# Graph network layer: six of 416 source tiles loaded row by row from SyncE instead of gathered by GpSimd

### What does this kernel compute?

```python
hsrc = h[src]                                   # 53125 x 128, row per edge
coef = w_comp[etype]                            # 53125 x 8
for b in range(8):
    msg = msg + hsrc @ weight[b] * coef[:, b][:, None]
node_repr = segment_sum(msg * norm, dst) + bias
x = layernorm(x + relu(node_repr))
# second layer
neigh = segment_sum(x[src] + edge_feat, dst)
h = relu(batchnorm(((1 + eps) * x + neigh) @ W1 + b1))
x = layernorm(x + h @ W2 + b2)
```

### Which lines change?

Six tiles (35, 99, 163, 227, 291 and 355) are no longer gathered by GpSimd. SyncE reads their source indices from DRAM into partitions 32 and 64 of a small tensor, loads sixteen of them at a time into registers, and issues one DMA of one row (512 B) for each, into one of two tiles of their own. 96 rows go out ahead of the first step, then sixteen at the end of each of 42 steps, 768 in all. TensorE waits for the rows of such a tile on a semaphore of its own. Three semaphores are merged into others (`rest_back` into `rows_back`, `x1_biased` and `centred` into one), with equal or stricter waits.

```diff
+    ROW_BURST, ROWS_AHEAD = 16, 96
+    ROW_STEPS = P // ROW_BURST
+    ROW_TILES = tuple(((k + 1) * ROW_STEPS - ROWS_AHEAD // ROW_BURST + 2) * GROUP + 3
+                      for k in range((GROUPS - 4) // ROW_STEPS))
+    assert min(ROW_TILES) >= RU * UNIT and max(ROW_TILES) < T - 1
+
+    def gathered_tiles(u):
+        return sum(t not in ROW_TILES for v in range(u % RU, u + 1, RU) for t in range(v * UNIT, (v + 1) * UNIT))
+
+    def rows_landed(k):
+        return 16 * (P * (k // 2 + 1) + (len(ROW_TILES) if k % 2 == 0 else 0))
...
-        base_row = sb("base_row", [1, GROUPS, 2, GU], I32)
+        index_rows = sb("index_rows", [P, 2 * U], I32)
+        base_row = index_rows[0:1, :].rearrange("p (g h j) -> p g h j", h=2, j=GU)
+        INDEX_TILES = 2 * U // P
+
+        def row_indices(k, lo, n):
+            row = 32 * (1 + k // INDEX_TILES)
+            lo += k % INDEX_TILES * P
+            return index_rows[row:row + 1, lo:lo + n]
...
+                def load_x_rows(first, n):
+                    k, lo = first // P, first % P
+                    if lo == 0 and k >= 2:
+                        sp.wait_ge(tiles_read, ROW_TILES[k - 2] + 1)
+                    rows = nc.values_load_multi_w_load_instructions(
+                        row_indices(k, lo, n), engines=(ENGINE.SP,), min_val=0, max_val=N - 1,
+                        skip_runtime_bounds_check_because="sources are node numbers")[1]
+                    for i, row in enumerate(rows):
+                        sp.dma_start(row_tiles[lo + i:lo + i + 1, k % 2, :], x[bass.ds(row, 1), :]).then_inc(row_in[k % 2], 16)
+
+                for k, t in enumerate(ROW_TILES):
+                    sp.dma_start(row_indices(k, 0, P), src[t * P:(t + 1) * P].rearrange("(a e) -> a e", a=1)) \
+                        .then_inc(row_in[0], 16)
                 load_attrs(0)
                 load_attrs(1)
+                sp.wait_ge(row_in[0], 16 * len(ROW_TILES))
+                for first in range(0, ROWS_AHEAD, ROW_BURST):
+                    load_x_rows(first, ROW_BURST)
                 for g in range(GROUPS):
...
                     for n in range(NRUNS):
                         if RUNS[n][5] == g:
                             load_run(n)
+                    if ROWS_AHEAD + g * ROW_BURST < len(ROW_TILES) * P:
+                        load_x_rows(ROWS_AHEAD + g * ROW_BURST, ROW_BURST)
...
                 for t in range(u * UNIT, (u + 1) * UNIT):
+                    if t in ROW_TILES:
+                        continue
                     if u >= RU:
                         pool.wait_ge(tiles_read, t - RU * UNIT + 1)
...
                 def gathered_product(u, i):
-                    nc.tensor.matmul(unit_psum(u)[:, 0:B, STARTS[i]:STARTS[i] + WIDTHS[i]],
-                                     gathered[:, (u * UNIT + i) % (RING * GROUP), 0:F],
+                    t = u * UNIT + i
+                    rows = gathered[:, t % (RING * GROUP), 0:F]
+                    if t in ROW_TILES:
+                        k = ROW_TILES.index(t)
+                        pe.wait_ge(row_in[k % 2], rows_landed(k))
+                        rows = row_tiles[:, k % 2, :]
+                    nc.tensor.matmul(unit_psum(u)[:, 0:B, STARTS[i]:STARTS[i] + WIDTHS[i]], rows,
                                      weighted_tiles(u // GU % 2, i)[:, u % GU, :, :], start=False,
                                      stop=False, skip_group_check=True).then_inc(tiles_read, 1)
...
-                    pe.wait_ge(gather_in[u % RU], (u // RU + 1) * 16 * UNIT)
+                    pe.wait_ge(gather_in[u % RU], 16 * gathered_tiles(u))
```

More of the change, by code:

```diff
@@ L277, in gnn_resnorm_kernel @@
         key_t = sb("key_t", [P, T])
-        base_row = sb("base_row", [1, GROUPS, 2, GU], I32)
+        index_rows = sb("index_rows", [P, 2 * U], I32)
+        base_row = index_rows[0:1, :].rearrange("p (g h j) -> p g h j", h=2, j=GU)
+        INDEX_TILES = 2 * U // P
+        assert len(ROW_TILES) <= 2 * INDEX_TILES
+        def row_indices(k, lo, n):
+            row = 32 * (1 + k // INDEX_TILES)
+            lo += k % INDEX_TILES * P
+            return index_rows[row:row + 1, lo:lo + n]
         extremes = sb("extremes", [1, 1])
@@ L340, in gnn_resnorm_kernel @@
         LOW = RING * GROUP * F
+        ROWS_AT = LOW_AT + KEYRING * UNIT * P // 2
+        assert ROWS_AT + 2 * F <= 26 * P
+        row_tiles = etype_hot_flat[:, ROWS_AT:ROWS_AT + 2 * F].rearrange("p (s f) -> p s f", f=F)
         W_AT = LOW + T
@@ L505, in gnn_resnorm_kernel @@
         gather_in = [sem(f"gather_in{i}") for i in range(RU)]
+        row_in = [sem(f"row_in{i}") for i in range(2)]
         attrs_in = [sem(f"attrs_in{i}") for i in range(2)]
@@ L527, in gnn_resnorm_kernel @@
         rows_back = sem("rows_back")
-        rest_back = sem("rest_back")
         res_done = sem("res_done")
@@ L571, in gnn_resnorm_kernel @@
         out_mm = sem("out_mm")
-        x1_biased = sem("x1_biased")
         rest_zeroed = sem("rest_zeroed")
-        centred = sem("centred")
+        biased_centred = sem("biased_centred")
         out_ready = sem("out_ready")
@@ L684, in load_late_rows_of_x @@
                     first, n = PARTS[LOOPED + 1]
-                    sp.dma_start(chunk_row(1, LOOPED + 1)[0:n, :], x[first:first + n, :]).then_inc(rest_back, 16)
+                    sp.dma_start(chunk_row(1, LOOPED + 1)[0:n, :], x[first:first + n, :]).then_inc(rows_back, 16)
                 def counts_of(b, first, last):
@@ L960, in _ @@
                 act.wait_ge(own_added, LOOPED + 2)
-                nc.scalar.activation(x1_t[:, :], x1_t[:, :], ACT.Identity, bias=b2_col[:, 0:1]).then_inc(x1_biased, 1)
+                nc.scalar.activation(x1_t[:, :], x1_t[:, :], ACT.Identity, bias=b2_col[:, 0:1]).then_inc(biased_centred, 1)
             def wide_slots(r):
@@ L1381, in into_out @@
                 product.then_inc(out_mm, 1)
-            pe.wait_ge(x1_biased, 1)
-            pe.wait_ge(centred, 2)
+            pe.wait_ge(biased_centred, 3)
             for p in range(7):
@@ L1612, in chunk_residual @@
                 node = chunk_row(2, k)[0:rows, 0:c * P]
[L1613 to L1616, removed]
+                dve.wait_ge(rows_back, 16 * (k + 1 if k < LOOPED else LOOPED + 2))
                 dve.wait_ge(agg_back, k + 1)
@@ L1785, in bias_x1 @@
             def bias_x1():
-                nc.vector.tensor_scalar(x1_t[:, :], x1_t[:, :], b2_col[:, 0:1], None, ALU.add).then_inc(x1_biased, 1)
+                nc.vector.tensor_scalar(x1_t[:, :], x1_t[:, :], b2_col[:, 0:1], None, ALU.add).then_inc(biased_centred, 1)
             def wide_round(r):
@@ L1871, in hidden_stats @@
                                        hidden[:, j, span(k, n)]).then_inc(bn_step, 1)
-            nc.vector.tensor_scalar(centre, ident[:, :], -1.0 / F, None, ALU.add).then_inc(centred, 1)
+            nc.vector.tensor_scalar(centre, ident[:, :], -1.0 / F, None, ALU.add).then_inc(biased_centred, 1)
             link(nc.vector.tensor_reduce(w2_sum[:, :], w2_sb, AX_X, ALU.add))
             nc.vector.scalar_tensor_tensor(w2_sb, w2_sum[:, :].unsqueeze(2).to_broadcast([P, 2, F]), -1.0 / F, w2_sb,
-                                           ALU.mult, ALU.add).then_inc(centred, 1)
+                                           ALU.mult, ALU.add).then_inc(biased_centred, 1)
             chunk_pipeline(dve, hidden_stats)
```

### What does the profiler show before the change?

One profiled execution on the slowest core, in us unless ns is written; L12 is line 12 of the kernel. 1 busy time (PEld: TensorE's weight loads), 2 busy tenths in 40 slices (PEclk: granted clock), 3 DMA queues, 4 the chain that ended last, 5 costly groups with the idle time before them and its releaser, 6 DMA issues.

```text
span 608.5 us, 12787 instructions
## 1 busy us (share of the span) xinstructions
PE 504.3 (83%) x3965; PEld 425.3 (70%) x3965; DVE 455.3 (75%) x1812; ACT 218.5 (36%) x323; POOL 403.5 (66%) x434
## 2 busy tenths in 40 slices
PE   4768787987767977886976999978889899789995
PEld 3448676766656765765775888757779888668775
DVE  6999999989867698966589798787844645426566
ACT  9904445454333253422342433422400000002276
POOL 6777777777777777777777777777777777710000
PEclk9988999997888997978987999979989999889998
DMA  5423856575665674655557679666775856481003
GB/s 134 122 54 89 272 181 198 173 250 174 187 202 128 189 257 140 217 193 187 180 165 245 192 229 305 205 215 198 219 235 168 278 168 186 118 290 58 3 2 105
DMA packets 98728, 108.18 MB, mean 178 GB/s; under 512 B 10965, under 2 KB 85702, under 8 KB 98658
## 3 DMA queue, kind: packets, MB, share of 16 engines
q1 hardware_dynamic: 79666, 77.81, 38.9%
q0 software_dynamic: 13312, 27.29, 16.7%
q10 hardware_dynamic: 5680, 2.23, 1.4%
HBM read 81.73 MB, written 25.56 MB: 176 GB/s over the span
## 4 chain that ended last, share of the span: by engine, by line
PE 42%; DVE 31%; DMA 12%; issue 6%; POOL 5%; DVEq 2%; ACT 1%; SPq 0%; ACTq 0%; POOLq 0%
PE psum L1215 13%; DMA gathered_flat<-in_x_dram,src_i 10%; PE psum L1132 8%; DVE etype_hot L1604 7%; PE psum L1190 7%; PE psum L1123 5%; POOL gathered_flat L824 5%; DVE etype_hot L1601 5%; DVE sums_flat L1716 5%; PE psum L1156 3%; DVE weighted L1489 3%; DVE adj_flat L1461 2%; DMA sums_flat<-in_x_dram 2%; PE psum L1355 2%; PE psum L1378 1%
## 5 line engine op out<-in xcount | busy, mean ns | idle before, releaser
L824 POOL DMA_INDIRECT gathered_flat<-in_x_dram,src_i x416 | 401.3, 965 | 130.0 <-issue 90.5
L909 ACT ACTIVATE adj_flat<-psum 128x500 f16<-128x500 f32 (+1 forms) x208 | 127.4, 612 | 246.4 <-PE psum L1156 241.3
L1132 PE MATMUL psum<-weighted,gathered_flat 128*128 128x96 f32 (+1 forms) x832 | 140.0, 295 | 29.7 <-DMA gathered_flat<-in_x_dram,src_i 29.5
L1123 PE MATMUL psum<-hot,attrs 128*128 128x60 f32 (+3 forms) x832 | 155.3, 273 | 2.4 <-DVE weighted L1489 2.4
L1123 PEld LDWEIGHTS psum<-hot,attrs 128*128 128x128 f32 x832 | 143.3, 205 | 11.6 <-issue 9.2
L1716 DVE TENSOR_TENSOR sums_flat<-psum,sums_flat 128x180 f32 x208 | 71.6, 344 | 105.9 <-PE psum L1123 75.5
L1132 PEld LDWEIGHTS psum<-weighted,gathered_flat 128*128 128x128 f32 x832 | 122.8, 208 | 33.3 <-DMA gathered_flat<-in_x_dram,src_i 33.2
L1604 DVE TENSOR_SCALAR etype_hot<-iota_key,key_t 128x300 f16<-128x300 f16 (+1 forms) x416 | 135.7, 328 | 0.0
L1156 PE MATMUL psum<-etype_hot 128*128 128x300 f16 (+1 forms) x416 | 127.3, 331 | 6.4 <-DVE etype_hot L1604 6.4
L1601 DVE TENSOR_SCALAR etype_hot<-iota_key,gathered_flat 128x128 f16<-128x128 f16 x416 | 106.7, 257 | 0.0
L1215 PE MATMUL psum<-sums_flat 128*128 128x264 f16 x594 | 77.8, 289 | 9.5 <-DVE weighted L1489 9.5
(11 more groups left out here) (157 smaller groups left out, 355.6 us busy)
## 6 DMA issues: line engine op xcount, KB each, us to landing
attrs<-in_edge_attr_dram SPq DMA_DIRECT2D x51, 512.0 KB
adjacency<-adj_flat SPq DMA_DIRECT2D x26, 900.0 KB
gathered_flat<-in_x_dram,src_i POOLq DMA_INDIRECT x416
coef<-adjacency SPq DMA_DIRECT2D x23, 288.0 KB, 6.0
sums_flat<-adjacency SPq DMA_DIRECT2D x9, 576.0 KB, 5.7
sums_flat<-adjacency SPq DMA_DIRECT2D x13, 288.0 KB, 4.9
sums_flat<-adjacency SPq DMA_DIRECT2D x6, 432.0 KB, 5.1
sums_flat<-adjacency SPq DMA_DIRECT2D x3, 360.0 KB, 3.8
```

Of the source, the lines that this page charges most:

```text
L824: pool.indirect_dma_start(gathered[:, t % (RING * GROUP), :], None, x[:, :], bass.IndirectOffsetOnAxis(src_i[:, t:t + 1], 0)).then_inc(gat ...
L909: nc.scalar.activation(window, counts, ACT.Copy).then_inc(counts_copied, 1)
L1123: product = nc.tensor.matmul(echoed_row(u, i), attrs[:, s * GROUP + j, :], hot_tiles(s, i)[:, u % GU, :].unsqueeze(1) .to_broadcast([P, EC ...
L1132: nc.tensor.matmul(unit_psum(u)[:, 0:B, STARTS[i]:STARTS[i] + WIDTHS[i]], gathered[:, (u * UNIT + i) % (RING * GROUP), 0:F], weighted_tile ...
```

### How long did it take before?

| | |
|---|---|
| time, median of 3 runs | 609.12 us (608.79 to 609.83) |
| time of the profiled execution | 610.29 us |
| span of its profile | 608.5 us |
| TensorE busy | 504.3 us (83%) |
| VectorE busy | 455.3 us (75%) |
| GpSimd busy | 403.5 us (66%) |
| ScalarE busy | 218.5 us (36%) |
| mean granted clock of TensorE | 0.927 |

### Faster or slower?

The kernel now needs 7.6% more time.

With the change the kernel took 655.62 us (median of 10 runs, 653.35 to 660.11) against 609.42 us beside it: ratio 1.0759, 95% interval 1.0728 to 1.079. It is 46 us slower.

What follows compares the result with a forecast made beforehand. GpSimd's gathers were taken to set the loop's pace, with TensorE close behind and also held up by vector work. From 609.1 us, 6 us of relief with SyncE's rows fitting its free time gave 603.0 us, range 600.0 to 612.0.

Steps and rivals of the forecast that it cites:

- The gain: GpSimd's queue: six gathers fewer at 1.28 us remove 7.7 us, of which TensorE can follow about 6 us.
- the price of a row on SyncE: SyncE's one-row loads: 0.30 us measured issue pitch, estimated 0.40 us with register work, 307 us for 768 rows.
- the 96 rows ahead of the loop: SyncE before the loop: some 38 us, perhaps making the third attribute load late by a few us.
- the room: SyncE's waiting in the 42 steps that get rows: about 344 us, room up to 0.45 us a row.
- how the loss was sized: Slower case at 0.50 us a row: 384 us into 344 us, 40 less 29.5 us slack, about 10 us slower; slower 0.25.

### Why was the prediction wrong?

**The main cause.** The changed kernel is slower because SyncE ran out of time: it issues 768 one-row loads with addresses from registers, and the attribute loads that TensorE needs for every group come behind them in its order. From 22 us to the attribute load of step 42 SyncE waited 373.8 of 433 us before, and 10.9 of 492.5 us after. What it did besides waiting grew from 59.2 to 481.6 us, so a row cost 422.4 / 768 = 0.55 us. That is 48.6 us more than the 373.8 us it had free, and with the 10.9 us it still waited (most of it until TensorE had read the tile that the next rows overwrite) that load left 59 us late (514.0 against 454.7 us). TensorE waited 57.5 us for attributes, where before no such wait showed. With the same rows at constant addresses, which moved the same packets and bytes, the kernel took 602.85 us in place of 655.62 us. That excludes the DMA queues as the cause.

**The gain was right in size.** The prediction took 6 us for six gathers fewer, by 1.28 us of GpSimd for each, less what TensorE can't follow. With rows that cost SyncE nearly nothing (one load for sixteen neighbouring rows) the kernel was 7.6 us faster than before (interval 5.4 to 9.8 us), and TensorE's waits for gathers fell from 29.5 to 15.3 us. The whole 6 x 1.28 = 7.7 us lies in that interval, and so does the 6 us.

**The step that failed is the price of a row on SyncE.** The prediction took 0.30 us for the issue of a one-partition load and added 0.10 us "with register work", 0.40 us in all, against room for 0.45 us. The 0.30 us held (0.30 us a row at constant addresses). The 0.10 us came from no row of a trace, and it is what the address work alone took: inside a burst a row took 0.41 us, 0.42 us on average over all (325 us for 768). What it left out are the loads of the indices into registers, 48 of them. With the gaps ahead of them and without waits they took 89 us, 0.12 us a row, and no row is issued meanwhile. Their median is 1.32 us, but those behind a store of counts took 2.64 us on average and up to 3.85 us. Rows and register loads together are 414 us of the 422 us. The last 8 us lie in issues that were there before: above all, the same 38 loads of counts took 28.5 us to issue in place of 18.4 us. In the same way the 96 rows ahead of the loop took 46.6 us, not 38.

The Trainium skill's "DMA: Bandwidth & Descriptors", section "Latency and other measured facts", gives `tensor_load` a floor of about 600 ns. The trace agrees as far as a floor goes: the shortest load of eight values took 0.70 us, of sixteen 1.15 us. That is 0.09 and 0.07 us a value, so by these two a larger burst would save little.

**The second step that failed is the room.** The prediction took SyncE to have 344 us free in the 42 steps and divided them among all 768 rows, which gave 0.45 us a row. The 344 us held (342.3 us), but 96 of the rows go out ahead of the steps, so it is 0.51 us for each of the 672 in them. And it isn't even. In the first twelve steps, 7.5 us each, 77.8 us were free, 0.41 us a row; in the other thirty, 10.4 us each, 264.5 us, 0.55 us a row. At 0.55 us a row the rows about fit into the later steps and overran each early one by 2.6 us. So the load that stood 19 us late at the start was 51 us late after twelve steps, and 59 us after 42.

**The third is how the loss was sized.** The prediction named this outcome, at 0.50 us a row and with a chance of 0.25 for slower, but priced it at 10 us: the overload less the 29.5 us that TensorE waited for gathers. That subtraction is wrong. SyncE's free time was read from a loop whose steps already held these waits for gathers, so they can't be taken off a second time. Slack elsewhere takes back a lateness that comes once; it doesn't speed up steps in which SyncE itself needs longer than the loop. Both kinds were seen. With the index loads kept and constant addresses the third attribute load was 8 us late and the kernel still took 603.86 us. In the changed kernel the load of step 42 was 59.3 us late and the whole span 50.8 us longer (659.3 against 608.5 us), so only 8.5 us were taken back, after the last row.

**The two parts of the loss.** The 96 rows ahead of the loop held the third attribute load back to 72.2 us from 53.3 us; the 42 steps added another 40 us. With 32 rows ahead, and so 46 steps with rows and not 42, the kernel took 644.21 us (two runs): 11 us less than the changed one, 34 us more than before. That puts most of the loss on the steps; the shares aren't exact, as the rows taken from the block went into four more steps. With eight rows a step and three tiles it took 606.03 us, a gain of 4.9 us. The threshold lies between eight and sixteen rows a step.

**What the relief is worth behind the loss stays open.** With the rows loaded but all 416 tiles gathered the kernel took 657.98 us (ratio 1.0742 to 1.0876), against the change's 655.62 us (1.0728 to 1.079): 3 us, with an interval of -1.4 to 7.6 us. In the changed kernel GpSimd waits 82 us for TensorE, which argues for little; the runs don't show it.

### What carries over to other kernels?

Before moving work to an engine that "only waits", price its whole step on that engine: issue, address arithmetic and register load for each item, with the mean and not the median of what varies. Compare it with the free time of the shortest steps, not only with the sum over the loop: here the first twelve steps had 0.41 us free for a row and the average 0.51 us. Where it doesn't fit, the overrun adds up step by step, for slack elsewhere takes back a delay only once. A move that fits is worth taking: half the rate gave a gain of 4.9 us where the full rate lost 46 us.

### What did the runs show of the hardware?

- SyncE issued one DMA of one row every 0.30 us at a constant address (0.25 us of it the DMA instruction) and every 0.41 us at an address from a register (0.23 us the DMA instruction, 0.04 us and 0.03 us the two register instructions, the rest gaps between them). The Trainium skill's "DMA: Bandwidth & Descriptors", section "Issuing engines are not separate DMA queues", calls the time to initiate a DMA "usually small relative to the DMA itself". Here the 768 loads of 512 B, with their register loads, took 414 us of SyncE's time, and the measurement decides: it set the time of the kernel.
- One load of sixteen rows took SyncE 0.34 to 1.84 us and moved as many packets as sixteen loads of one row (81214 on that queue in both kernels, busy for 39.5% and 40.5% of the span). The number of DMAs cost SyncE's time, and hardly the queue's.
- Loading sixteen indices from SBUF into registers took SyncE 1.19 us on average with no store of counts since the last burst, and 2.64 us behind one (11 of these 25 with no load of counts in between: 3.53 us).
- TensorE's granted clock was lower in the stretch in which it waited for attributes: 0.86 on average from 75 to 515 us, against 0.91 from 75 to 455 us before. An average between its two levels, 1.2 and 2.4 GHz. With the rows at constant addresses, where it waited for no attributes, it was 0.94 from 75 to 447 us, so the lower clock came with the waits. Its busy time over the whole span was 13.5 us longer than before; how much of the loss the clock made was not measured by itself.
